# Reading a cross-attention kernel's global mask flag two slots later, with a reordered opening

**Trace summary.** The page is one execution under the profiler, slowest core; times in us unless marked ns, Lnnn a source line. Parts: engine busy times, 40 slices in busy tenths (PEclk is TensorE's granted clock), DMA queues, the critical chain, the costliest instruction groups (busy, mean ns, idle before and its releaser), DMA issues.

```text
span 1131.7 us, 27312 instructions
## 1 busy us (share of the span) xinstructions
PE 1086.9 (96%) x10956; PEld 369.7 (33%) x10956; DVE 991.4 (88%) x1177; ACT 971.5 (86%) x1852; POOL 261.2 (23%) x446
## 2 busy tenths in 40 slices
PE   4979999999999999999999999999999999998995
PEld 2113333333333333333333333333333333332332
DVE  5979999999999999989999999999999899999901
ACT  4648899888998899978998889988998889988993
POOL 4000510144003410135101531045101351012000
PEclk8559999999999999999999999999999999999997
DMA  8850142202421023111522024210331112220000
GB/s 280 315 163 12 20 139 68 45 15 50 125 50 44 19 68 113 50 43 19 154 53 45 17 50 124 51 42 21 86 115 38 34 23 84 52 46 20 2 2 11
DMA packets 50067, 76.54 MB, mean 68 GB/s; under 512 B 8729, under 2 KB 42641, under 8 KB 49937
## 3 DMA queue, kind: packets, MB, share of 16 engines
q1 hardware_dynamic: 45320, 63.91, 21.1%
q0 software_dynamic: 3392, 7.08, 1.8%
q10 hardware_dynamic: 1224, 3.75, 1.0%
HBM read 56.07 MB, written 2.10 MB: 51 GB/s over the span
## 4 chain that ended last, share of the span: by engine, by line
PE 86%; DVE 8%; issue 3%; DMA 1%; ACT 1%; ACTq 0%; POOL 0%; POOLq 0%; DVEq 0%; SPq 0%
PE PO L662 38%; PE PX L654 20%; PE PM L580 19%; PE PX L563 4%; DVE peaks L966 4%; DVE peaks L951 3%; PE PX L704 2%; PE PX L552 1%; PE PX L683 1%; ACT probs L893 1%; DMA bkv_sb<-in_bkv 1%; DMA k_op<-k_part 1%; PE PX L574 1%; PE PM L607 0%; PE PX L694 0%
## 5 line engine op out<-in xcount | busy, mean ns | idle before, releaser
L966 DVE TENSOR_REDUCE peaks<-PM 128x2 f32<-128x802 f32 x992 | 924.3, 986 | 61.8 <-PE PM L580 54.1
L893 ACT ACTIVATE probs<-PX 128x512 f32<-128x512 f32 (+1 forms) x1664 | 886.5, 595 | 63.6 <-PE PX L654 57.3
L662 PE MATMUL PO<-probs,v_op 128*32 128x256 f32 x6656 | 517.7, 391 | 0.2
L580 PE MATMUL PM<-k_op,q_op 48*128 48x401 bf16 (+1 forms) x2048 | 364.7, 346 | 21.6 <-DVE peaks L966 9.8
L654 PE MATMUL PX<-q_op,k_op 51*128 51x512 bf16 (+1 forms) x1664 | 348.6, 386 | 0.3
L662 PEld LDWEIGHTS PO<-probs,v_op 128*32 128x32 f32 x6656 | 139.0, 108 | 223.1 <-issue 155.7
L580 PEld LDWEIGHTS PM<-k_op,q_op 48*128 48x128 bf16 x2048 | 101.2, 94 | 266.4 <-DVE peaks L966 112.6
L654 PEld LDWEIGHTS PX<-q_op,k_op 51*128 51x128 bf16 (+1 forms) x1664 | 115.1, 95 | 185.3 <-ACT probs L893 165.4
L1083 POOL TENSOR_TENSOR att<-oq_sb,recip 128x128 f32<-128x128 f32 x32 | 12.9, 402 | 425.4 <-DVE recip L997 425.4
L1053 POOL CAST max_part<-neg_max 128x16 bf16<-128x16 f32 x32 | 6.4, 199 | 266.8 <-DVE neg_max L957 266.8
L563 PE MATMUL PX<-ctxT_sb,wkv_sb 128*128 128x400 f32 (+1 forms) x128 | 52.5, 538 | 1.5 <-DMA bkv_sb<-in_bkv 1.5
(11 more groups left out here) (77 smaller groups left out, 347.2 us busy)
## 6 DMA issues: line engine op xcount, KB each, us to landing
ctxT_sb<-in_ctxT SPq DMA_DIRECT2D x24, 400.0 KB, 6.2
pieces<-in_maskN SPq DMA_DIRECT2D x10, 800.5 KB, 8.0
maskT_sb<-in_maskT SPq DMA_DIRECT2D x8, 896.0 KB, 6.7
mask_sb<-in_maskN POOLq DMA_DIRECT2D x8, 800.5 KB, 6.7
mask_sb<-in_maskN SPq DMA_DIRECT2D x8, 800.5 KB, 4.5
maskT_sb<-in_maskT SPq DMA_DIRECT2D x8, 640.0 KB
k_op<-k_part SPq DMA_DIRECT2D x62, 75.0 KB
ctxT_sb<-in_ctxT SPq DMA_DIRECT2D x8, 401.0 KB, 8.4
```

The lines of the kernel that those rows point to most:

```text
L580: return nc.tensor.matmul(out, lhsT=q_op[p][TILE * u:TILE * u + PAD, col:col + P], rhs=k_op[p][TILE * u:TILE * u + PAD, s0:s0 + w], start= ...
L662: last = nc.tensor.matmul(PO[32 * j:32 * j + VW, 0:L], lhsT=v_op[p][0:n, st, j % 2, w:w + VW], rhs=probs[0:n, ring, j, a:a + L], start=st ...
L893: nc.scalar.activation(probs[0:n, (ST * p + st) % PRING, half * 2 + u, :], PX[use % 3][0:n, :], ACT.Exp).then_inc(px_taken, 1)
L966: nc.vector.tensor_reduce(peaks[:, pair % 2, :, g, lt, c], PM[mod][:, :, 0:MB + 1], axis=AX.X, op=ALU.max)\
```

**Starting point.**

| what | value |
|---|---|
| time, median of 3 runs | 1132.78 us (1130.06 to 1134.5) |
| profiled execution, its own time | 1133.63 us |
| span of its trace | 1131.7 us |
| granted TensorE clock, mean | 0.966 |
| TensorE (PE) busy | 1086.9 us, 96% |
| VectorE (DVE) busy | 991.4 us, 88% |
| ScalarE (ACT) busy | 971.5 us, 86% |
| GpSimd (POOL) busy | 261.2 us, 23% |
| chain that ended last | PE 86%, DVE 8%, issue 3%, DMA 1%, ACT 1% |

**Computes.**

```python
q = hidden_state @ Wq + bq          # [8, 256, 256]
k = encoder_hidden_state @ Wk + bk  # [8, 1601, 64]
v = encoder_hidden_state @ Wv + bv
# q -> b k g l d (8 heads, 4 groups, d = 8); k, v -> b k s d
scores = jnp.einsum('bkgld,bksd->bkgls', q, k) * scale
scores = scores + encoder_attention_mask[:, :, None, :, :]
attn = jax.nn.softmax(scores, axis=-1)
out = jnp.einsum('bkgls,bksd->bkgld', attn, v)
out = out.transpose(0, 3, 1, 2, 4).reshape(b, l, H)
x = out @ Wo + bo + hidden_state
return layernorm(x) * gamma + beta
```

**Change tried.**

- The second flag is read between slots 1 and 2 instead of among the lead chunks. Slots 0 and 1 run in the code that the first flag chose; where that flag is set, the second is not read. The branch of the second flag stands inside that of the first.
- Of the 14 mask pieces, 12 are scanned ahead of slot 0, and the last two inside slots 0 and 1 (letter S). The product and the copy that make the second flag are in slot 1 (letter G).
- The first mask pieces are loaded by SyncE, behind the first copies into `k_op`, instead of by ScalarE's queue. One of the two heads' first copies goes to GpSimd's queue, with a semaphore of its own.
- Biases have semaphores of their own, and are issued after both weights; TensorE waits for the weights only.
- VectorE, not GpSimd, splits the maxima of pair 0, and they are turned ahead of lead chunk 1 instead of 3.
- ScalarE scans the second half of batch 0's mask after the projection KV 1 instead of after Q 1. The loads of batch 1's x and context and of the transposed mask change places with others in SyncE's queue.

```diff
-FIRST_TURN = 3
+FIRST_TURN = 1
-LEAD_FLAG, LEAD_FIRST = 3, 6
+EARLY_PIECES = 12
+LAST_FIRST = 1
 ORDER = {
-    1: "EEkKMEEMBAQMEEMBQMEEAMEEMBEEMAEEMOAMEEMkKMEEMBEEMAEEMBEEMBMEEAMEEMkKMEEMBEEMkKMEEMAAMEEBMEEMBEEMAEEMBVT...
+    1: "EEkKMEEMBAQMEEMBQMEEAMEEMBEEMAEEMOAMEEMkKMEEMBEEMAEEMBEEMBMEEAMEEMSkKMEEMBEEMkKMEEMAAMEEBMEEMBGEEMAEEMBVT...
-    0: "EMEEMBEEMBEEMAEEMBM...
+    0: "EMEEMBEEMSBEEMAEEMBM...
...
+            elif c == "S" and self.pair <= LAST_FIRST:
+                add("SCAN", EARLY_PIECES + self.pair)
+            elif c == "G" and self.pair == LAST_FIRST:
+                add("FLAG", use=run.px)
+                run.named["G"] = run.px
+                run.px += 1
...
         @block.sync
             load_first_q(sp, 0, first_q_loaded)
-            load_first_k(sp, 0, (0, 1))
-            load_first_k(sp, 1, (0,))
-            load_piece(sp, 4)
+            load_first_k(sp, 0, (0,), first_k_loaded[0])
+            load_piece(sp, 0)
+            load_piece(sp, 1)
+            load_first_k(sp, 1, (0,), first_k_loaded[1])
+            for i in range(2, 5):
+                load_piece(sp, i)
...
-            for i in range(9, PIECES):
+            for i in range(9, EARLY_PIECES):
                 load_piece(sp, i)
             sp.wait_ge(pads_ready[2], 1)
             load_slot(0, 2)
+            sp.wait_ge(max_loaded[0], 32)
+            load_piece(sp, EARLY_PIECES)
+            load_piece(sp, EARLY_PIECES + 1)
             load_x(1)
-            sp.wait_ge(max_loaded[0], 32)
+            sp.wait_ge(pads_ready[3], 1)
+            load_slot(0, 3)
             load_maskT(0, 0)
             load_maskT(0, 1)
-            sp.wait_ge(pads_ready[3], 1)
-            load_slot(0, 3)
...
         @block.tensor
-            def lead_chunk(k, with_mask):
-                use, flag_use = MCH + k, len(PROJECTION)
-                if k == LEAD_FLAG:
-                    sum_over_partitions(LT + PIECES, PX[flag_use % 3], flag_use)
-                if k == FIRST_TURN:
-                    turn_max(0, use % 2, use)
-                peak_chunk(0, 1, k, use % 2, use, with_mask)
             def first_part(with_mask):
                 for k in range(MCH):
                     first_chunk(k, with_mask)
                     keep_clock(k)
-                for k in range(LEAD_FIRST):
-                    lead_chunk(k, with_mask)
+                for k in range(FIRST_LEAD):
+                    use = MCH + k
+                    if k == FIRST_TURN:
+                        turn_max(0, use % 2, use)
+                    peak_chunk(0, 1, k, use % 2, use, with_mask)
+                for s in slots[:LAST_FIRST + 1]:
+                    slot_steps(s, with_mask)
             def second_part(with_mask):
...
-                for k in range(LEAD_FIRST, FIRST_LEAD):
-                    lead_chunk(k, with_mask)
-                for s in slots:
+                for s in slots[LAST_FIRST + 1:]:
                     slot_steps(s, with_mask)
...
-            pe.wait_ge(q_weights_loaded, 32)
+            pe.wait_ge(q_weights_loaded, 16)
...
             with pe.If(first_mask == 0):
                 first_part(False)
+                pe.wait_ge(px_taken, run.named["G"] + 1)
+                go(pe)
+                any_mask = pe.value_load(flag[0:1, 1:2].bitcast(I32))
+                with pe.If(any_mask == 0):
+                    second_part(False)
+                with pe.Else():
+                    second_part(True)
             with pe.Else():
                 first_part(True)
-
-            pe.wait_ge(px_taken, len(PROJECTION) + 1)
-            go(pe)
-            any_mask = pe.value_load(flag[0:1, 1:2].bitcast(I32))
-            with pe.If(any_mask == 0):
-                second_part(False)
-            with pe.Else():
                 second_part(True)
...
         @block.scalar
-            for dst, src in ((wq_sb, wq), (bq_sb, bq)):
-                act.dma_start(dst[:], src).then_inc(q_weights_loaded, 16)
-            for dst, src in ((wkv_sb, wkv), (bkv_sb, bkv)):
-                act.dma_start(dst[:], src).then_inc(kv_weights_loaded, 16)
-            act.wait_ge(kv_weights_loaded, 32)
-            act.wait_ge(consts_ready, 3)
+            act.dma_start(wq_sb[:], wq).then_inc(q_weights_loaded, 16)
+            act.dma_start(wkv_sb[:], wkv).then_inc(kv_weights_loaded, 16)
+            act.dma_start(bq_sb[:], bq).then_inc(q_bias_loaded, 16)
+            act.dma_start(bkv_sb[:], bkv).then_inc(kv_bias_loaded, 16)
+            act.wait_ge(consts_ready, 2)
...
-            load_first_k(act, 1, (1,))
-            for i in range(PIECES):
+            load_first_k(act, 1, (1,), first_k_loaded[1])
+            for i in range(EARLY_PIECES):
                 scan_piece(i)
-            take_flag(LT + PIECES, 1, PX[len(PROJECTION) % 3], len(PROJECTION))
...
         @block.vector
             reduce_pair(0, MCH - 1)
+            split_max(dve, nc.vector, 0, 0)
...
         @block.gpsimd
             load_first_q(pool, 1, first_q_pool_loaded)
+            load_first_k(pool, 0, (1,), first_k_pool_loaded)
...
-            split_max(0, 0)
             load_max(0, 0)
```

More of the change, by code:

```diff
@@ L79 @@
 ORDER = {
-    1: "EEkKMEEMBAQMEEMBQMEEAMEEMBEEMAEEMOAMEEMkKMEEMBEEMAEEMBEEMBMEEAMEEMkKMEEMBEEMkKMEEMAAMEEBMEEMBEEMAEEMBVTMEEMAEEMBEEMAEEMBVMEEMAAM",
+    1: "EEkKMEEMBAQMEEMBQMEEAMEEMBEEMAEEMOAMEEMkKMEEMBEEMAEEMBEEMBMEEAMEEMSkKMEEMBEEMkKMEEMAAMEEBMEEMBGEEMAEEMBVTMEEMAEEMBEEMAEEMBVMEEMAAM",
     2: "EEEMBBEMEEMABMEEEMAOMEEMAEEBMEEBMEMEEAMEEAMEEBMEEBMEEMAEEMAEEMAEEMBEEMEBMEEBTMEEMEABMEEAMEEBMEEMAEMEEBMEEAME",
     3: "EAMEEMBEEAMEEMBBMEEEMAOMEEMAEEBMEEAMEEMBEEAMEEBMEEMAEEMBEEMAEEBMEEMAEEMBEEMAEEMBEEAMEEBTMEEMBEEMAEEMBEEMAEEMA",
-    0: "EMEEMBEEMBEEMAEEMBMEEMEAMEEAMEEMBEEMAEEMOBMEEMBEEMAEEMBEEMAaMEEMABMwWMEEMBEEAMEEBMEEAMEEMBAEEMBTMEEAMEEBMEEAMEEMAEEBMM",
+    0: "EMEEMBEEMSBEEMAEEMBMEEMEAMEEAMEEMBEEMAEEMOBMEEMBEEMAEEMBEEMAaMEEMABMwWMEEMBEEAMEEBMEEAMEEMBAEEMBTMEEAMEEBMEEAMEEMAEEBMM",
 }
@@ L170, in __init__ @@
         self.m = MCH + self.lead
-        self.px, self.pm = len(PROJECTION) + 1, MCH + self.lead
+        self.px, self.pm = len(PROJECTION), MCH + self.lead
 PROJECTION = [("Q", 0), ("Q", 1), ("KV", 0), ("KV", 1), ("KV", 2), ("KV", 3), ("FLAG", 0), ("VT", 0), ("VT", 1)]
@@ L254, in build @@
         q_weights_loaded = sem("q_weights_loaded")
+        q_bias_loaded = sem("q_bias_loaded")
         kv_weights_loaded = sem("kv_weights_loaded")
+        kv_bias_loaded = sem("kv_bias_loaded")
         out_weights_loaded = sem("out_weights_loaded")
@@ L265, in build @@
         first_q_pool_loaded = sem("first_q_pool_loaded")
+        first_k_pool_loaded = sem("first_k_pool_loaded")
         first_k_loaded = [sem(f"first_k_loaded{h}") for h in range(2)]
@@ L357, in normalize, with split_max @@
                 ops.tensor_tensor(y_out[:, t, :], z_sb[:, t, :], beta_sb[:], ALU.add).then_inc(ln_step, 1)
+        def split_max(eng, ops, pair, p):
+            eng.wait_ge(max_done, pair + 1)
+            src = neg_max[:, p % 2, :].rearrange("p (u a) -> p u a", u=2)
+            rest = max_rest[:].rearrange("p (u a) -> p u a", u=2)
+            go(eng)
+            ops.tensor_copy(max_part[:, :, 0, :], src).then_inc(max_split, 1)
+            eng.wait_ge(max_split, 4 * pair + 1)
+            ops.tensor_tensor(rest, src, max_part[:, :, 0, :], ALU.subtract).then_inc(max_split, 1)
+            eng.wait_ge(max_split, 4 * pair + 2)
+            go(eng)
+            ops.tensor_copy(max_part[:, :, 1, :], rest).then_inc(max_split, 1)
+            eng.wait_ge(max_split, 4 * pair + 3)
+            ops.tensor_tensor(max_part[:, :, 2, :], rest, max_part[:, :, 1, :], ALU.subtract)\
+                .then_inc(max_split, 1)
+            eng.wait_ge(max_split, 4 * pair + 4)
+            go(eng)
         early = probs[:].rearrange("p r j l -> p (r j l)")
@@ L377, in load_first_q, with load_first_k @@
                                   q_part[a:a + HD, qpart:qpart + 1, :].to_broadcast([HD, n, HALF])).then_inc(loaded, 16)
-        def load_first_k(eng, h, which):
+        def load_first_k(eng, h, which, loaded):
             a, e = ((0, 2 * MB), (2 * MB, S))[h]
@@ L385, in load_first_k @@
                     eng.dma_start(k_op[0][TILE * u + row:TILE * u + row + n * HD, a:e],
-                                  k_part[64 + u * HD:64 + (u + 1) * HD, 0:n, a:e]).then_inc(first_k_loaded[h], 16)
+                                  k_part[64 + u * HD:64 + (u + 1) * HD, 0:n, a:e]).then_inc(loaded, 16)
         @block.sync
@@ L482, in _ @@
             sp.wait_ge(first_q_pool_loaded, 6 * 16)
+            sp.wait_ge(first_k_pool_loaded, 3 * 16)
             for h in range(2):
-                sp.wait_ge(first_k_loaded[h], 6 * 16)
+                sp.wait_ge(first_k_loaded[h], (3 + 3 * h) * 16)
             sp.sem_inc(slot_loaded[0], LOADS)
@@ L616, in first_chunk @@
                 if k in (0, MCH // 2):
-                    pe.wait_ge(first_k_loaded[c // 2], 6 * 16)
```

(33 more changed lines are left out.)

**Effect.** Change in run time: -0.43%.

The changed kernel takes 1127.66 us (median of 10 runs, 1126.69 to 1129.45) against 1132.88 us before: a ratio of 0.9957, 95% interval 0.9946 to 0.9967, 5.2 us less.

What follows compares the result with a forecast made beforehand. Only the opening was taken to act on the path, with the later slots bound by TensorE; 4.5 + 2.2 - 3 - 1.3 = 2.4 us, plus some for an earlier clock, gave 1129.5 us, range 1123.5 to 1136.

Steps and rivals of the forecast that it cites:

- The start of the peaks at 24 us, a gain of 4.5 us: Opening: with k_op copies on two queues ahead of the mask pieces, first peak products start at 24 us instead of 28.55.
- The biases: Opening: ScalarE waits until 10.85 us for a bias; waiting only for what each step needs was to remove this.
- The gain at the start passes on: Opening to slots: the 4.5 us from the earlier peaks was added in full to the other terms.
- The stop at the flag moves and costs 3 us in its new place: Between slots 1 and 2: the flag's stop returns while everything waits for TensorE, 2.5 to 4 us, say 3.
- A gain of 2.2 us behind the peaks: Lead chunks: the 4.00 us stop moves out, against VectorE now splitting the maxima; gain 2.2 us.
- 1.3 us for two scans: Slots 0 and 1: two scans of 1.54 us plus sums among ScalarE's exponentials cost about 1.3 us in all.
- 0.9 us for the split of the maxima: Behind the peaks: VectorE splits the maxima itself, a cost of about 0.9 us.
- 0.9 us for the clock: Added to the sum: some further gain where TensorE's clock returns earlier.
- The strongest way to the other side: Between slots 1 and 2: the stop drops the clock to 0.50 again, costing some 6 us and ending at 1136 us.

**Why the time fell into the range, and which steps did not hold.**

**What made the result.** The change took 1127.66 us against 1132.88 us, where 1129.5 us had been predicted. Its largest part is one that its name does not tell: the second branch stands inside the first, so TensorE no longer jumps over the unused arm of the first branch in the middle of the work. Before, that jump lasted 3.84 us in the trace, and TensorE stood 4.00 us between the last product ahead of it and the first behind it. Nesting alone, in the kernel before, took 1129.62 us, 3.2 us of the 5.2 (ratio 0.9973, interval 0.9961 to 0.9985). Un-nesting alone, in the changed kernel, took 1134.55 us, 6.9 us more (6.6 us without one execution of 4182.52 us). The second part is the order of the first loads: put back in the changed kernel it took 1131.17 us, 3.5 us more; alone in the kernel before it gave nothing that can be told (1131.44 us, ratio 0.9990, 0.9979 to 1.0001). Moving the flag's read, the change's name, is worth nothing that can be told: with all else kept and the flag back at its old place the kernel took 1127.91 us. Nesting and loads together, with nothing else of the change, were not run, so what VectorE's split of the maxima and their earlier turning into rows are worth stays open.

**The start of the peaks at 24 us, a gain of 4.5 us.** The size held: 23.97 us, 5.14 us earlier. The reason held in part, so that the size is partly luck. From the end of the four passes that split the first half of k to the first peak product it took 3.3 us instead of 8.9, as the copies into `k_op` no longer ran beside the mask pieces: 5.6 us won. The biases, which the prediction counted as a second source, won nothing, and 0.5 us was lost: the projections of k and v began at 8.18 instead of 10.89 us, but the four passes ended at 20.16 instead of 19.66 us. GpSimd's scaling of the q bias, whose load is now issued behind both weights, waits until 9.08 us instead of 5.75 and its memsets follow it, so that a cast on VectorE ran beside them for 4.39 us instead of 0.43 us. With the loads reordered and the biases as they were, the peaks even started at 21.19 us (some 1.8 us of that gain came from eight products for k and v that took 2.97 us there and 4.75 us in the trace before; what slowed them is not shown). With only the memsets put first in the changed kernel, the peaks started at 19.90 us and the kernel took 1123.60 us.

**The gain at the start passes on.** The prediction added this gain to the others. In the change it did pass on, but not by itself: with the loads reordered alone, in the kernel before, the peaks started 7.9 us earlier, and ScalarE's first exponential, with which the slots begin, came 1.98 us later. TensorE stood 7.58 us for the flag, which needed all 14 mask pieces scanned, and 6.63 us at the jump, which lasted 6.40 us in that trace.

**The stop at the flag moves and costs 3 us in its new place.** This is the step that failed. TensorE's first product behind the flag shows "4.00 <-issue", 4.00 us of waiting. The prediction knew that the jump over the other arm would go, but left 2.5 to 4 us of this wait to reading the flag and branching. The read took 0.32 us and its branch, not taken, 0.08 us; 3.32 us of the wait was the taken jump that closed the branch before it. Read between slots 1 and 2, the flag cost 0.30 us for the read and 0.27 us for its product, not 3 us. The trace of before could have told it: the first flag is read at 21.19 us in the same way, and that read took 0.50 us and its branch 0.10 us.

**A gain of 2.2 us behind the peaks, and 1.3 us for two scans.** The first was about right: from the start of the peaks to the first exponential the lead grew from 5.14 to 7.00 us, 1.86 us. The prediction does not work its 2.2 us out; the stop of 4.00 us less its 0.9 us for the split of the maxima would be 3.1 us. VectorE had stood 3.33 us at the stop, and for the split its pause behind the peaks grew from 0.53 to 1.82 us, which leaves 2.04 us. The scans were priced too low. Net, slot 0 lost 0.43 us and the scan in slot 1 0.72 us, 1.15 us together. But the scan in slot 0 took the lead from 7.38 to 5.56 us, 1.82 us, and 1.01 us came back where the granted clock rose from 0.50 to 1.00, a gain that the prediction counted apart from the scans. So the two scans cost 2.54 us and not 1.3: in slot 0 ScalarE had no room for one, as the lead stayed at 3.8 us over the same exponentials with the flag at its old place and no scan there.

**The sum.** Forecast: 4.5 + 2.2 - 3 - 1.3 = 2.4 us, and with 0.9 us for the clock 1129.5 us. Measured on the trace: 5.14 + 1.86 - 0.57 - 1.15 = 5.28 us ahead at slot 2 (5.25 by the starts of ScalarE's exponentials), against 5.2 us of the medians. The stop, priced at 3 us instead of 0.57, accounts for 2.4 us of the difference; the scans, priced 1.2 us too low, hid a part of it. The range, 1123.5 to 1136 us, had room for either; that the sum came this near is in part luck, as errors cancelled.

**The strongest way to the other side.** A stop between slots 1 and 2 that drops the clock did not come, as the read cost 0.30 us there and the granted clock stayed at 1.00. It is real, though: un-nested, the branch gave a stop of 3.75 us there, and the granted clock was 0.50 (1.2 GHz) for 3.4 us behind it. The kernel's median was 1134.55 us, near the 1136 us forecast for that case, and three of its executions took 1137.2 to 1138.1 us.

**Why the flag's place drops out.** With the flag read between slots 1 and 2, VectorE did not stand 3.58 us for the 14th scan, and the first exponential was 7.00 us ahead of before instead of 3.46 us. Slots 0 and 1 then paid 1.75 us net for two scans and the flag, while with the flag at its old place the lead grew to 5.59 us, 1.7 us of it where the clock rose. At slot 3 the two stand at 5.32 and 5.59 us. The clock rose 10.0 us after the first exponential with the old place and 13.6 us after it with the change; the times of many runs agree, but how much of the catching up each of them had is not shown.

**What to carry to other kernels.**

A branch has two prices: reading the value and not jumping was cheap here (0.4 us), while the jump over a long unused arm lasted 3.5 to 6.4 us in the middle of the work; nest what follows into the arm that is taken, so that the jump falls at the end. An "issue" wait behind control flow has to be taken apart, by the loads and branches among the engine's instructions, before it is priced. And work that is started earlier can collide where it did not before: look at what runs beside an operation, not only ahead of it.

**What the runs showed of the hardware.**

- Taken jumps of TensorE over an unused arm took 3.84 us (kernel before), 3.54 us (branch un-nested, between slots) and 6.40 us (loads alone reordered in the kernel before); branches that were not taken 0.06 to 0.10 us. In each a transfer of 16,384 bytes on an instruction queue started 1.4, 1.0 and 4.0 us after the jump, and the jump ended 2.4 to 2.6 us later. The Trainium skill, "Runtime: NRT & Kernel Launch", section "Instruction fetch mechanics", says that a taken branch to a target outside the pages at hand must wait for a DMA fetch of its page; the traces agree, by these transfers and lengths. Until that transfer started the DMA engines were busy for 92%, 7% and 93% of the time in the three jumps, so busy DMA engines may have held it back in the longest; this was not tried.
- A 128x512 cast from f32 to bf16 on VectorE took 4.39 us beside GpSimd's memsets of `v_op` (4.37 us, from 10.05 us), where it ended 0.3 us after them, and 0.43 us once they were moved ahead. The Trainium skill, "SBUF — State Buffer", section "Who interferes with whom", says that a cast in a two-port mode and a GpSimd instruction exclude each other for a whole instruction. The trace agrees that the two excluded each other, but the cast waited for the whole run of four memsets, not for one.
- The granted clock fell to 0.50 behind a stop of 3.75 us and was back 3.4 us later; in the opening of the changed kernel it stayed at 0.50 from 16.9 to 74.9 us although the products and their fillers kept TensorE busy for 14.95 of 15 us between 30 and 45 us. In the eight traces it rose 10.0 to 15.7 us after the first exponential; nothing that was run shows what sets this moment.
